# The order of one attention chunk on TensorE and VectorE: spreading first, tables apart from additions

## The chip, the cores and the metric

The kernel runs on one core of a Trainium2 chip. The metric is device time in microseconds (us) of one execution; less is better. The core has four compute engines that run their own programs and meet only through semaphores: TensorE (PE; PEld is its weight load), VectorE (DVE), ScalarE (ACT) and GpSimd (POOL). SyncE (SP) issues transfers and waits. An instruction that waits for a semaphore holds everything that stands behind it in its engine's program.

## The reference, cut to what matters

Four layers follow one another on 3125 nodes with 256 features: a relational graph layer, a mixture of experts, a two-layer graph attention, and a second mixture of experts. The change touches the attention alone, which runs `gat_conv` twice over 50,000 edges that are sorted by destination:

```
def gat_conv(x, src, dst, W, a_src, a_dst, b):
    h = (x @ W).reshape(N, HEADS, HEAD_DIM)              # 8 heads of 32
    alpha_s = jnp.einsum('nhc,hc->nh', h, a_src)
    alpha_d = jnp.einsum('nhc,hc->nh', h, a_dst)
    e = alpha_s[src] + alpha_d[dst]
    e = jnp.where(e > 0, e, NEG_SLOPE * e)
    m = jax.ops.segment_max(e, dst, num_segments=N)
    ex = jnp.exp(e - m[dst])
    denom = jax.ops.segment_sum(ex, dst, num_segments=N)
    alpha = ex / (denom[dst] + 1e-16)
    msg = h[src] * alpha[:, :, None]
    out = jax.ops.segment_sum(msg, dst, num_segments=N)
    return out.reshape(N, HEADS * HEAD_DIM) + b
```

## The kernel before

The edges stand in 196 blocks of 256. A step joins one block to one tile of 128 destination nodes; a block that straddles two tiles is used in two steps, so there are 221 steps. Steps go in chunks of 8: 28 chunks, the last of which has 5 steps. This is done for layer 0 and again for layer 1.

GpSimd (`pool_gat`, L1416) gathers the projected rows of the source nodes, two indirect transfers of 128 rows for each block, 392 for a layer, into a ring of 25 blocks. It waits for room in the ring on `w_ok`, which VectorE raises once for each weighed step. SyncE waits for each landing and raises `ld_ok` (L781).

The loops of the three other engines are software pipelined by hand over three chunks: in one turn, c is the oldest chunk, n = c + 1, q = c + 2.

ScalarE: `scores(q)` copies the source scores of eight steps (L1452) once the last block of the chunk has landed; then it takes the exponential of the rescaling factor `fc` (L1469), widens the chunk's one-hot matrices (L1460), takes the exponential of the edge scores (L1472) and issues the loads for a later chunk.

TensorE, in this order: `scores(q)`, two transposes (L1483); `products(c, 4, 8)`, the weighted sums of steps 4 to 7 of the oldest chunk (L1523 and L1524; each of the two fp32 matmuls is two passes); `expand(n)`, 16 small matmuls (L1494) that spread the tables of the tiles over their edges, each with an address from a register; `maxima(q)`, two transposes back (L1502) and 16 small matmuls (L1511); `products(n, 0, 4)`. Product j writes bank j % 4, so product 4 waits for the addition of step 0.

VectorE, in this order: `tables(n)` (L1578 to L1589, then the five casts and subtractions of `thirds`, L1551 to L1559, the last of which raises `sp_ok` for `expand`), woven operation by operation with `adds(c, 0, 4)` (L1606), which add the products of the first four steps to the sums; one copy of `across(q)` (L1633); the scan of `ends(q)` (L1618), which reads what `scores(q)` left in its bank; then `weights_of(n)` (L1668 to L1684), which waits for `expand(n)`, woven with the rest of `ends(q)` (L1622, which waits for the transposes back, then `thirds` again); one addition of step 4; `weigh(n)` (L1694), eight multiplications of gathered rows by their weights, woven with the rest of `adds(c, 4, 8)` and with `values(q)` (L1641 to L1659); `open_sums(n)` (L1708) rescales the tile's sum. `weave` takes one operation from each of its chains in turn.

After the last chunk of layer 0, VectorE goes on with the denominators (L1735) and the second projection.

Of the kernel before, what the change touches and what calls it, by code (L numbers as in the profile page):

```python
# [11 lines left out]
ALU = mybir.AluOpType  # L12
# [16 lines left out]
CH = 8  # L29
# [36 lines left out]
def weave(*chains):  # L66
    for _ in turns_of(*chains):
        pass


def none():
    return iter(())
# [13 lines left out]
def build(nc, a, out):  # L86
    with ExitStack() as ctx:
# [207 lines left out]
        n = 2 * R * D  # L295
# [1067 lines left out]
        def steps_of(c):  # L1363
            return min(CH, SU - c * CH)
# [111 lines left out]
        def pe_gat(L):  # L1476
            def scores(c):
                k = L * NCH + c
                ten.wait_ge(as_ok, CH * (k + 1))
                if c:  # L1480
                    ten.wait_ge(sm_ok, k)
                for n in range(2):
                    t = ten.transpose(B[7][0:8 * CH, n * P:(n + 1) * P], AS[c % 2][:, n * 8 * CH:(n + 1) * 8 * CH], ident[:, :])  # L1483
                t.then_inc(sc_ok, 1)

            def expand(c):
                b, k = c % 2, L * NCH + c
                ten.wait_ge(sp_ok, k + 1)
                ten.wait_ge(d_ot[b], 16 * (L * NCH // 2 + c // 2 + 1))
                if c:  # L1490
                    ten.wait_ge(ee_ok, k)
                for j in range(CC):
                    t = TB[:, bass.ds(to_.at(c * CH + j // 2), 48)]
                    mm = ten.matmul(B[4 + j % 2][:, 48 * (j // 2):48 * (j // 2) + 48], OT[b][:, j * P:(j + 1) * P], t,  # L1494
                                    start=True, stop=True)
                return mm

            def maxima(c):
                b, k = c % 2, L * NCH + c
                ten.wait_ge(scan_ok, k + 1)  # L1500
                for n in range(2):
                    t = ten.transpose(B[7][:, EW + n * 8 * CH:EW + (n + 1) * 8 * CH], SC[:, n * P:(n + 1) * P],  # L1502
                                      ident[0:8 * CH, 0:8 * CH])
                t.then_inc(back_ok, 1)
                ten.wait_ge(d_ob[b], 16 * (L * NCH // 2 + c // 2 + 1))
                ten.wait_ge(sb_ok, k + 1)
                if c:
                    ten.wait_ge(vv_ok, k)
                for j in range(CC):
                    n = 25 * (j // 2)  # L1510
                    mm = ten.matmul(B[6][:, n:n + 25], OHb[b][:, j, :], SB[:, j, 0:25], start=(j % 2 == 0), stop=(j % 2 == 1))  # L1511
                mm.then_inc(mx_ok, 1)

            def products(c, j0, j1):
                b, k = c % 2, L * NCH + c
                for j in range(j0, min(j1, steps_of(c))):
                    n, t = j % 4, SU * L + c * CH + j
                    ten.wait_ge(w_ok, CH * k + j + 1)
                    if j == 0:
                        ten.wait_ge(oh_ok, k + 1)  # L1520
                    if c * CH + j > 3:
                        ten.wait_ge(ad_ok, t - 3)
                    ten.matmul(B[n][:, 0:MSG], OH[b][:, 2 * j, :], WG[:, j, 0, :], start=True, stop=False)  # L1523
                    mm = ten.matmul(B[n][:, 0:MSG], OH[b][:, 2 * j + 1, :], WG[:, j, 1, :], start=False,  # L1524
                                    stop=True)
                return mm

            for i in range(-2, NCH):
                c, n, q = i, i + 1, i + 2
                c_on, n_on, q_on = (0 <= k < NCH for k in (c, n, q))  # L1530
                if q_on:
                    scores(q)
                if n_on:
                    to_.load(n * CH)
                if c_on:
                    products(c, 4, 8).then_inc(pr_ok, 1)
                if n_on:
                    expand(n).then_inc(spread_ok, 1)
                if q_on:
                    maxima(q)  # L1540
                if n_on:
                    products(n, 0, 4).then_inc(pr_ok, 1)
# [22 lines left out]
        def dve_gat(L):  # L1565
# [10 lines left out]
            def tables(c):  # L1576
                mx = mo_.at(c * CH)
                v = after_own(vec.tensor_tensor(ln_, M[:, bass.ds(mx, 8 * CH)], tad[:, bass.ds(mo_.at(c * CH), 8 * CH)],  # L1578
                                                ALU.add), state["max"])
                yield  # L1580
                v = leaky(ln_, ln_, v)
                yield
                if c:
                    f = dv.put(vec.tensor_tensor(lo_, Mo, tad[:, bass.ds(mo_.at(c * CH), 8)], ALU.add))
                    yield
                    f = leaky(lo_, lo_, f)
                    yield
                    vec.wait_ge(dv.sem, f)
                    vec.tensor_tensor(fc, lo_, ln_[:, 0:8], ALU.subtract).then_inc(f_in, 1)  # L1589
                    vec.wait_ge(spread_ok, L * NCH + c)  # L1590

                def place(t):
                    o = TB[:, bass.ds(tb_.at(c * CH), 48 * CH)].rearrange("p (n c) -> p n c", c=48)
                    return o[:, :, 8 + 16 * t:16 + 16 * t]

                yield from thirds(place, heads_of(ln_), heads_of(tmid), sp_ok, v)

            def adds(c, j0, j1):
                for j in range(j0, min(j1, steps_of(c))):
                    t = SU * L + c * CH + j  # L1600
                    if c or j:
                        vec.wait_ge(ad_ok, t)
                    if j == 0 and "rescaled" in state:
                        vec.wait_ge(dv.sem, state["rescaled"])
                    o = ACC[:, bass.ds(ao_.at(c * CH + j), MSG)]
                    ins = vec.tensor_tensor(o, o, B[j % 4][:, 0:MSG], ALU.add)  # L1606
                    if j < 4:
                        ins.wait_op(pr_ok, 2 * (L * NCH + c) + 1, "sem-ge")
                    else:
                        ins.wait_op(pr_ok, 2 * (L * NCH + c + 1), "sem-ge")  # L1610
                    ins.then_inc(ad_ok, 1)
                    yield
# [17 lines left out]
            def across(c):  # L1630
                k = L * NCH + c
                la = laT[:, c * CC:(c + 1) * CC].rearrange("p (s o) -> p s o", o=1)
                dv.put(vec.tensor_copy(SB[:, :, 8:9], la))  # L1633
                yield
# [52 lines left out]
            def weigh(c):  # L1687
                k = L * NCH + c
                gv_.load(c * CH)
                vec.wait_ge(x_ok, k + 1)  # L1690
                for j in range(CH):
                    gm = block_at(gv_.at(c * CH + j))[:, :, 0:MSG].rearrange("p a (h c) -> p a h c", c=HW)
                    ex = EX[c % 2].rearrange("p (a s) h -> p a s h", a=2)[:, :, j, :].rearrange("p a (h o) -> p a h o", o=1)
                    vec.tensor_tensor(WG[:, j].rearrange("p a (h c) -> p a h c", c=HW), gm, ex.to_broadcast([P, 2, 8, HW]),  # L1694
                                      ALU.mult).then_inc(w_ok, 1)
                    if j == 1:
                        ao_.load(c * CH)
                    if j == 3 and c + 1 < NCH:
                        tb_.load((c + 1) * CH)
                    yield  # L1700
# [16 lines left out]
            for i in range(-2, NCH):  # L1717
                c, n, q = i, i + 1, i + 2
                c_on, n_on, q_on = (0 <= k < NCH for k in (c, n, q))
                weave(tables(n) if n_on else none(), chain(adds(c, 0, 4) if c_on else none(), across(q) if q_on else none()))  # L1720
                scan = ends(q) if q_on else none()
                if L and i == -2:
                    for g in range(NGR):
                        t = slice(g * GT, g * GT + GT)
                        vec.tensor_tensor(X[:, t, :], X[:, t, :],
                                          bb2[1].rearrange("p (o c) -> p o c", o=1).to_broadcast([P, GT, D]), ALU.add)
                weave(islice(scan, 1))
                weave(weights_of(n) if n_on else none(), scan)
                late = adds(c, 4, 8) if c_on else none()
                weave(islice(late, 1))  # L1730
                weave(chain(turns_of(weigh(n) if n_on else none(), late), open_sums(n) if n_on else none()),
                      values(q) if q_on else none())
# [655 lines left out]
```

## Time and profile before

| | |
|---|---|
| median of 3 runs | 2679.35 us (2676.32 to 2682.38) |
| the profiled execution | 2677.93 us |
| its span, first to last instruction | 2676.1 us |
| mean granted clock of TensorE | 0.837 of 2.4 GHz |
| busy share: PE, DVE, ACT, POOL | 72%, 58%, 34%, 52% |
| first to last gather of attention, layer 0 | 1306.3 to 1812.9 us |
| first to last gather of attention, layer 1 | 1909.0 to 2414.5 us |

The profile is one execution. The 1.8 us between its time and its span lie outside the instructions. Busy shares are averages over stages that have different limits; the two attention layers take some 557 us each of the span, and only they matter here. In the rows, the name of a line number is that of the kernel before; `banks` is PSUM, and `xn`, `nrmT` and `arena` are SBUF.

### The profile page before, as it was taken

To read this page: it belongs to the slowest core of one execution; us is meant where nothing else is said; L and a number is where in the kernel's file an instruction comes from. 1 tells how busy PE (TensorE), PEld (TensorE's weight loads), DVE (VectorE), ACT (ScalarE), POOL (GpSimd) and SP (SyncE) were. 2 spreads that over 40 slices of the span, in tenths; PEclk is the share of its full clock that TensorE was granted. 3 is DMA by queue.
4 is the path that set the end of the run, shared out by engine and by line. 5 is a ranking of instruction groups with operands and counts; after the bars stand their busy time and mean duration, and the time that the engine had idled before them with its cause. 6 is when DMAs were issued, how large, how long until landed. Compare 5 with 4: busy or idle time off the path is not lost.

```text
span 2676.1 us, 37834 instructions
## 1 busy us (share of the span) xinstructions
PE 1923.5 (72%) x10306; PEld 1533.7 (57%) x10306; DVE 1565.4 (58%) x5038; ACT 922.5 (34%) x2028; POOL 1390.1 (52%) x1415
## 2 busy tenths in 40 slices
PE   7999766666666699996456666665456666765799
PEld 5888644444445699996345545554344455554477
DVE  5200134333436655556467887888467887888744
ACT  4344499996001244443211111111311111112522
POOL 1100277777770243332377777771477777772233
PEclk9999977877775799998778887887768888887899
DMA  5444577776333799996455555551455555551000
GB/s 208 197 198 189 198 239 246 235 240 192 104 104 104 247 353 351 353 351 217 155 159 163 170 174 160 174 175 33 134 159 159 175 176 159 176 174 32 1 24 25
DMA packets 207423, 473.88 MB, mean 177 GB/s; under 512 B 33230, under 2 KB 100370, under 8 KB 200750
## 3 DMA queue, kind: packets, MB, share of 16 engines
q0 software_dynamic: 63520, 179.35, 23.4%
q1 hardware_dynamic: 112878, 190.07, 19.8%
q10 hardware_dynamic: 30816, 101.99, 10.6%
q8 instruction: 92, 1.51, 0.2%
q14 instruction: 117, 0.96, 0.1%
HBM read 367.19 MB, written 104.90 MB: 176 GB/s over the span
## 4 chain that ended last, share of the span: by engine, by line
PE 38%; POOL 27%; issue 14%; DVE 13%; DMA 4%; DVEq 1%; POOLq 1%; ACT 1%; SPq 0%; ACTq 0%
POOL arena L1416 15%; POOL arena L774 12%; PE banks L421 10%; PE banks L1209 8%; PE banks L1221 3%; PE banks L1523 3%; PE banks L1524 2%; DMA arena<-ht,srcT 2%; DVE arena L1694 2%; DVE arena L1606 2%; PE banks L1375 1%; DMA arena<-tr,idx1T 1%; PE banks L1494 1%; PE banks L2113 1%; DVE arena L1659 1%
## 5 line engine op out<-in xcount | busy, mean ns | idle before, releaser
L1416 POOL DMA_INDIRECT arena<-ht,srcT x784 | 775.6, 989 | 312.4 <-issue 232.9
L774 POOL DMA_INDIRECT arena<-tr,idx1T x392 | 375.0, 957 | 327.1 <-DMA tr<-arena 207.9
L802 PE MATMUL banks<-arena 128*128 x884 | 318.7, 517 | 186.4 <-SPq L781 172.9
L1523 PE MATMUL banks<-arena,XT 128*128 128x264 f32 x884 | 365.1, 503 | 105.7 <-DVE arena L1694 72.7
L802 PEld LDWEIGHTS banks<-arena 128*128 128x128 f32 x884 | 212.5, 257 | 292.4 <-issue 258.8
L1524 PE MATMUL banks<-arena,XT 128*128 128x264 f32 x884 | 337.1, 470 | 0.0
L1694 DVE TENSOR_TENSOR arena<-arena,nrmT 128x528 f32<-128x528 f32 x448 | 312.8, 700 | 20.2 <-ACT nrmT L1472 19.9
L1523 PEld LDWEIGHTS banks<-arena,XT 128*128 128x128 f32 x884 | 206.2, 247 | 171.0 <-DVE arena L1694 84.3
L421 PE MATMUL banks<-parts 128*128 128x512 f32 x1200 | 276.1, 392 | 4.7 <-DVE parts L381 4.7
L825 DVE TENSOR_TENSOR X<-X,banks 128x256 f32 x221 | 91.5, 414 | 312.2 <-PE banks L802 311.3
L421 PEld LDWEIGHTS banks<-parts 128*128 128x128 f32 x1200 | 226.8, 189 | 52.6 <-issue 5.3
L1524 PEld LDWEIGHTS banks<-arena,XT 128*128 128x128 f32 x884 | 215.8, 244 | 52.8
L1209 PE MATMUL banks<-arena 128*128 128x128 f32 x2080 | 244.5, 275 | 0.7 <-DMA arena<-in_L_ffn_w_dram 0.7
L1209 PEld LDWEIGHTS banks<-arena 128*128 128x128 f32 x2080 | 239.0, 193 | 0.9 <-DMA arena<-in_L_ffn_w_dram 0.9
L1452 ACT COPY xn<-arena 128x16 f32 x448 | 54.4, 202 | 487.3 <-SPq L781 480.4
L1606 DVE TENSOR_TENSOR arena<-arena,banks 128x264 f32 x442 | 188.3, 426 | 11.2 <-PE banks L1524 1.0
L433 ACT COPY arena<-banks 128x512 f32<-128x512 f32 x200 | 116.9, 587 | 161.2 <-PE banks L421 156.2
L1098 POOL DMA_INDIRECT ys<-arena x65 | 64.9, 999 | 189.4 <-DVE arena L1277 189.4
L1483 PE MATMUL banks<-ident,xn 128*64 128x128 f32 x112 | 24.9, 307 | 186.8 <-ACT xn L1452 186.7
L816 DVE TENSOR_SCALAR arena<-iorow,dlT,nrmT 128x128 f32<-128x128 f32 x442 | 136.4, 360 | 31.8 <-PE banks L421 31.8
L750 ACT ACTIVATE arena<-iorow,dlT 128x128 bf16<-128x128 f32 x448 | 133.8, 387 | 11.3 <-ACT arena L741 11.3
L1483 PEld LDWEIGHTS banks<-ident,xn 128*64 128x64 f32 x112 | 8.5, 115 | 208.9 <-ACT xn L1452 154.5
(364 smaller groups left out, 3109.8 us busy)
## 6 DMA issues: line engine op xcount, KB each, us to landing
arena<-in_L_ffn_w_dram SPq DMA_DIRECT2D x195, 512.0 KB, 6.0
tr<-arena SPq DMA_DIRECT2D x50, 1024.0 KB, 3.9
XT<-otd ACTq DMA_DIRECT2D x52, 512.0 KB, 4.0
arena<-ohd ACTq DMA_DIRECT2D x52, 512.0 KB, 5.8
arena<-dld ACTq DMA_DIRECT2D x28, 512.0 KB, 5.0
otd<-arena ACTq DMA_DIRECT2D x28, 512.0 KB, 4.8
ohd<-arena ACTq DMA_DIRECT2D x28, 512.0 KB, 3.1
arena<-ht,srcT POOLq DMA_INDIRECT x784
```

The costliest lines, as they stand in the source:

```text
L421: mm = ten.matmul(B[b][:, :], x[c][:, k, :], w[:, k, 2 * j:2 * j + 2, :].rearrange("p r d -> p (r d)"), start=(n == 0), stop=(n == 5))
L433: act.copy(stage[:, i % 2, j * 512:(j + 1) * 512], B[j % 6][:, :]).then_inc(ev_ok, 1)
L750: v = ac.put(act.activation(OHs[b][:, j * P:(j + 1) * P], iorow[:, :], ACT.Abs, scale=-1.0, bias=dlT[:, q:q + 1]))
L774: pool.indirect_dma_start(Gr[:, o:o + D], None, TR, bass.IndirectOffsetOnAxis(ap=idx1T[:, q:q + 1], axis=0)).then_inc(d_g[b % NG], 16)
L802: mm = ten.matmul(B[n][:, 0:D], OHr[:, n, h, :], Gr[:, h * D:][:, bass.ds(o, D)], start=(h == 0), stop=(h == 1))
L816: vec.tensor_scalar(OHr[:, n, h, :], iorow[:, :], dlT[:, q:q + 1], nrmT[:, q:q + 1], ALU.is_equal, ALU.mult).then_inc(oh_r, 1)
L1209: mm = ten.matmul(B[bank][:, h * P:(h + 1) * P], W[b][:, k, h * P:(h + 1) * P], xTt[c][:, k, :], start=(k == 0), stop=(k == 1))
L1416: pool.indirect_dma_start(Gall[:, o:o + ROW], None, HT[L], bass.IndirectOffsetOnAxis(ap=srcT[:, q:q + 1], axis=0)).then_inc(d_g[b % NG], 16)
L1523: ten.matmul(B[n][:, 0:MSG], OH[b][:, 2 * j, :], WG[:, j, 0, :], start=True, stop=False)
L1524: mm = ten.matmul(B[n][:, 0:MSG], OH[b][:, 2 * j + 1, :], WG[:, j, 1, :], start=False, stop=True)
L1606: ins = vec.tensor_tensor(o, o, B[j % 4][:, 0:MSG], ALU.add)
L1694: vec.tensor_tensor(WG[:, j].rearrange("p a (h c) -> p a h c", c=HW), gm, ex.to_broadcast([P, 2, 8, HW]), ALU.mult).then_inc(w_ok, 1)
```

## The change

TensorE's turn begins with the load of its address registers and `expand(n)`; `scores(q)` and `products(c, 4, 8)` follow it. VectorE weaves `tables(n)` with `across(q)` alone, and `adds(c, 0, 4)` follow as a chain of their own. `weigh` of the last chunk does its 5 steps instead of 8, and the last of them raises `w_ok` by 4, so that the count stays. ScalarE, GpSimd and SyncE keep their programs.

```diff
@@ pe_gat
             for i in range(-2, NCH):
                 c, n, q = i, i + 1, i + 2
                 c_on, n_on, q_on = (0 <= k < NCH for k in (c, n, q))
+                if n_on:
+                    to_.load(n * CH)
+                    expand(n).then_inc(spread_ok, 1)
                 if q_on:
                     scores(q)
-                if n_on:
-                    to_.load(n * CH)
                 if c_on:
                     products(c, 4, 8).then_inc(pr_ok, 1)
-                if n_on:
-                    expand(n).then_inc(spread_ok, 1)
                 if q_on:
                     maxima(q)
                 if n_on:
@@ dve_gat, weigh(c)
-                for j in range(CH):
+                for j in range(steps_of(c)):
...
                     vec.tensor_tensor(WG[:, j].rearrange("p a (h c) -> p a h c", c=HW), gm, ex.to_broadcast([P, 2, 8, HW]),
-                                      ALU.mult).then_inc(w_ok, 1)
+                                      ALU.mult).then_inc(w_ok, 1 + CH - steps_of(c) if j + 1 == steps_of(c) else 1)
@@ dve_gat, the loop
-                weave(tables(n) if n_on else none(), chain(adds(c, 0, 4) if c_on else none(), across(q) if q_on else none()))
+                weave(tables(n) if n_on else none(), across(q) if q_on else none())
+                weave(adds(c, 0, 4) if c_on else none())
                 scan = ends(q) if q_on else none()
...
                 weave(islice(scan, 1))
                 weave(weights_of(n) if n_on else none(), scan)
                 late = adds(c, 4, 8) if c_on else none()
                 weave(islice(late, 1))
```

## Rows read from the trace of the kernel before

**Rows 1.** The page's chain of work that ended last, shares by line.

```profile
POOL arena L1416 15%; POOL arena L774 12%; PE banks L421 10%; PE banks L1209 8%; PE banks L1221 3%; PE banks L1523 3%; PE banks L1524 2%; DMA arena<-ht,srcT 2%; DVE arena L1694 2%; DVE arena L1606 2%; PE banks L1375 1%; DMA arena<-tr,idx1T 1%; PE banks L1494 1%; PE banks L2113 1%; DVE arena L1659 1%
```

**Rows 2.** Line 1416, layer 0: ns min/median/max, first and last start; idle until, us, times.

```profile
L1416 POOL DMA_INDIRECT arena<-ht,srcT x392: 949/954/1478, 1306.3 to 1812.9; - x196
...
  DVE arena L1694: 0.6, 2
```

**Rows 3.** Line 1578, first operation of a VectorE turn, chunks 2 to 27, layers 0 and 1.

```profile
L1578 DVE TENSOR_TENSOR arena<-arena x26: 224/224/227, 1384.5 to 1844.7; 128x64 f32 x26
...
L1578 DVE TENSOR_TENSOR arena<-arena x26: 224/225/227, 1988.3 to 2444.9; 128x64 f32 x26
```

**Rows 4.** Timeline of VectorE, turn of chunk 26, layer 0: start, us, what [idle before].

```profile
1827.13 0.23 DVE L1578 TENSOR_TENSOR arena<-arena 128x64 f32 x1
...
1829.41 0.16 DVE L1589 TENSOR_TENSOR arena<-arena 128x8 f32<-128x8 f32 x1
...
1830.45 0.19 DVE L1559 CAST arena<-arena 128x64 f32 x1
...
1833.11 0.29 DVE L1668 TENSOR_TENSOR xn<-banks,xn 128x128 f32<-128x128 f32 x1 [1.88 <-PE banks L1494]
1833.37 0.29 DVE L1622 TENSOR_TENSOR xn<-banks,laT 128x128 f32<-128x128 f32 x1
...
1844.73 0.22 DVE L1578 TENSOR_TENSOR arena<-arena 128x64 f32 x1
```

**Rows 5.** Timeline of TensorE, the same turn.

```profile
1827.92 0.68 PE L1523 MATMUL banks<-arena,XT 128*128 128x264 f32 x2 [1.56 <-DVE arena L1606]
...
1831.56 1.51 PE L1494 MATMUL banks<-arena,XT 128*128 x16
1833.00 0.33 PE L1502 MATMUL banks<-ident,xn 64*128 64x64 f32 x2
```

**Rows 6.** Timeline of TensorE, turn of chunk 23, layer 0.

```profile
1772.58 0.41 PE L1483 MATMUL banks<-ident,xn 128*64 128x128 f32 x2 [3.25 <-ACT xn L1452]
1773.33 0.80 PE L1523 MATMUL banks<-arena,XT 128*128 128x264 f32 x2 [0.35 <-issue]
...
1778.65 0.56 PE L1494 MATMUL banks<-arena,XT 128*128 x16
```

**Rows 7.** Timeline of TensorE, turn of chunk 0, layer 0.

```profile
1346.85 0.64 PE L1483 MATMUL banks<-ident,xn 128*64 128x128 f32 x2 [12.95 <-ACT xn L1452]
1347.75 2.22 PE L1494 MATMUL banks<-arena,XT 128*128 x16 [0.27 <-issue]
...
1354.55 1.25 PE L1523 MATMUL banks<-arena,XT 128*128 128x264 f32 x2 [1.06 <-DVE arena L1694]
...
1360.82 0.61 PE L1524 MATMUL banks<-arena,XT 128*128 128x264 f32 x2
```

**Rows 8.** Timeline of VectorE, turn of chunk 0, layer 0: first and last of the tables.

```profile
1336.84 0.23 DVE L1578 TENSOR_TENSOR arena<-arena 128x64 f32 x1
...
1338.35 0.45 DVE L1559 CAST arena<-arena 128x64 f32 x1
```

**Rows 9.** Stretches of chunk 26: length, busy PE, PEld, DVE, ACT, POOL, PEclk, DMA, GB/s.

```profile
1827.90:1831.50 3.60, 3.58 (x16) 3.04 (x17) 3.09 (x14) 1.90 (x2) 0.00 (x0) 1.00 0.00 0
1833.50:1837.30 3.80, 0.58 (x16) 0.51 (x16) 3.43 (x16) 0.31 (x1) 0.00 (x0) 0.72 0.00 0
1837.30:1842.00 4.70, 4.64 (x11) 3.62 (x12) 4.70 (x17) 0.00 (x0) 0.00 (x0) 0.50 0.00 0
```

**Rows 10.** Timeline of VectorE at the end of layer 0.

```profile
1850.85 0.29 DVE L1668 TENSOR_TENSOR xn<-banks,xn 128x128 f32<-128x128 f32 x1 [2.60 <-PE banks L1494]
...
1856.89 3.17 DVE L1694 TENSOR_TENSOR arena<-arena,nrmT 128x528 f32<-128x528 f32 x5
...
1860.76 2.71 DVE L1606 TENSOR_TENSOR arena<-arena,banks 128x264 f32 x5 [0.35 <-PE banks L1524]
1863.61 0.34 DVE L1735 TENSOR_SCALAR arena<-arena 128x208 f32<-128x208 f32 x1
```

## The prediction

> **What bounds the kernel now.** I read the chain of work that ended last first. The gather of the two attention layers, line 1416, is its largest entry [rows 1]; the reader is to see that a POOL line leads it and not the PE or DVE lines that the change edits. The view of that line then gives the pace: in layer 0, 392 gathers from 1306.3 to 1812.9 us, (1812.9 - 1306.3) / 391 = 1.296 us each, and only 0.6 us of it waiting for VectorE to free ring space [rows 2]. A chunk of 8 of the 221 steps needs 392 x 8 / 221 = 14.19 gathers, so it takes 18.39 us to fetch. Next the first operation of VectorE's turns: from chunk 2 to chunk 27 there are 25 turns, (1844.7 - 1384.5) / 25 = 18.41 us each in layer 0 and (2444.9 - 1988.3) / 25 = 18.26 us in layer 1 [rows 3]. The loop runs at the pace of the gather.
>
> How much slack has it? The turn of chunk 26 began when all its data had long landed (the last gather started at 1812.9). Call its start T: 1827.13. It lasts until 1844.73, 17.60 us [rows 4]. So the loop's own time is 17.6 and the slack 18.39 - 17.60 = 0.8 us a turn. An edit that makes a turn shorter gains nothing but at the layers' ends; one that makes it over 0.8 us longer is paid 50 times.
>
> Inside the turn, two waits of VectorE on TensorE matter: L1668 waits 1.88 us for the expansion, and L1622, the second operation of the weave that follows, needs the transposes back [rows 4]. TensorE starts products 4 to 7 at T + 0.79, the expansion at T + 4.43, the transposes at T + 5.87 [rows 5]; L1622 starts at T + 6.24. From L1622 to the next turn are 1844.73 - 1833.37 = 11.36 us, VectorE's own work, which the change leaves alone [rows 4].
>
> **The change, part by part.** What moves is the chain up to L1622. Before, products 4 to 7 could start as soon as VectorE had made its first addition, and ran beside the tables. Now they stand behind the expansion, which stands behind all of the tables, and the transposes back still stand behind the products. VectorE issues in order: L1668 may be ready early, but L1622 comes next in the unchanged weave, and everything after it waits with it.
>
> Tables: chunk 0 shows them without additions, from 1336.84 to 1338.35 and the last cast, 0.2 us, so 1.7 us [rows 8]; later chunks have three more small operations of 0.16 us [rows 4], with their hand-over 0.5 us. I take 2.2 us, not under 2.0 nor over 2.5.
>
> Expansion: the trace has it three ways. Behind products at full clock 1.51 us [rows 5], behind products at half clock 0.56 us [rows 6], and behind an idle TensorE 2.22 us [rows 7]. The first two had products in front, during which the sequencer could work out the sixteen addresses; now it is held by the wait for the tables and has nothing in front. I take 2.2 and keep 0.56 for the range.
>
> Scores: 0.4 to 0.64 us [rows 6, 7]; 0.6, since they follow the same idle time. The chunk's data are no later than that: the gather no longer sets the pace.
>
> Products 4 to 7: eight pairs of passes. At full clock they take 1831.56 - 1827.92 = 3.64 us [rows 5, 9]. At half clock (1.2 GHz) seven take 1360.82 - 1354.55 = 6.27 us, so eight take 7.2 [rows 7]. In chunk 23, where the clock fell just after their start and rose again within them, they took 1778.65 - 1773.33 = 5.32 us [rows 6]. Which applies? Before, there are two breaks in a turn. After the transposes TensorE is busy for only 0.58 of 3.80 us, and the products behind that run at a granted 0.50 [rows 9]; this is the long break. The other, ahead of products 4 to 7, is 1.56 us [rows 5] and mostly leaves the clock at 1.00 [rows 9]. Now the second break grows too: from the end of products 0 to 3, past T + 2.2, to T + 5, with nothing in it but small matmuls and two transposes. It looks like the long one, so I let the products begin at half clock and recover within the burst: 5.7 us, a little above rows 6, where the first pair still ran fast.
>
> The Trainium skill, "TensorE: Matmul & The Clock Gate", section "Why this matters for your kernels", asks that matmul bursts be free of idle gaps between them, because a gap brings the lower clock back. By that rule the products pay half clock and the sum is the one below; without it the first rival's sum holds. Rows 9 agree with it for the break that exists today.
>
> Transposes back and hand-overs: 0.33 us and 0.04 to L1622 [rows 4, 5], with the hand-over from the tables 0.5 in all.
>
> L1622 then starts at T + 2.2 + 2.2 + 0.6 + 5.7 + 0.5 = T + 11.2 instead of T + 6.24, and the turn lasts 11.2 + 11.4 = 22.6 us. That is more than the gather's 18.39: GpSimd gets to wait for ring space, and the loop sets the pace.
>
> Additions 0 to 3 on their own: five of them take 2.71 us [rows 10], so four take 2.2; tables and additions together 4.4 instead of 3.5 us (1827.13 to the end of the last cast) [rows 4]. This costs nothing as long as VectorE waits for L1622 until T + 11.2; with that cover gone it is 0.9 us a turn. The wait at L1668 goes away, 1.88 us, and L1622's takes its place.
>
> Last chunk: three multiplications less, 3 x 3.17 / 5 = 1.9 us a layer [rows 10], on the path because nothing follows but the additions. Against it, in that last turn the addition of step 4, which stands ahead of the multiplications, waits for slower products. Together between -4.5 us (also 2.6 us of wait gone [rows 10]) and +2; I take -0.5 a layer. ScalarE and the transfers keep their order, and no queue is passed but TensorE's.
>
> Sum: layer 0, 25 x (22.6 - 18.41) = +105; layer 1, 25 x (22.6 - 18.26) = +108; ends -1. On the profiled execution's 2677.9 us that is 2890 us. It lies 1.4 us below the median of the runs, which changes nothing at this size.
>
> **The rivals.**
> - *The clock holds.* Products at 3.6 us and scores at 0.4: L1622 at T + 8.9, turn 20.3, 25 x (1.9 + 2.0) = +98: 2775 us. For it: the second break of today mostly leaves the clock up. Against it: the break grows beyond the first one's length.
> - *The expansion comes in a burst* of 0.56 us: turn 20.95, +131: 2808 us. For it: half of today's turns could show it, whenever something slow stands in front. Against it: rows 7, where the wait was right ahead. The same page of the Trainium skill, section "Architectural detail: the array is 16x 32x32, not 1x 128x128", says that TensorE's deep queue pulls weight loads ahead of running matmuls; by that rule the expansion is nearer 0.56, and rows 5 to 7 show all three cases.
> - *Half clock throughout*: products 7.2, turn 24.2, +290: 2965 us.
> - *Not slower: the transposes come in time.* If L1622 started by T + 18.39 - 11.36 = T + 7.0, the gather would go on setting the pace, and only the ends would gain: 1.9 and 1.7 us a layer, 2671 us. For that the products would have to be done within 7.0 - 2.2 - 2.2 - 0.6 - 0.5 = 1.5 us, or with a burst of an expansion within 3.1 us; they take 3.64 at full clock. It decides only if the tables or the expansion are far shorter than every row.
>
> **How the numbers follow.** The forecast 0.57 (turns of 21.6 to 23.6 us, 2840 to 2940), the clock holds 0.15, the burst 0.12, half clock throughout 0.07, not slower 0.06, something near no change 0.03. The range reaches down to the full-clock case and up a little beyond the forecast's own: 2775 to 2945; it leaves out the case that is not slower, the half clock throughout, and parts of the others, some 2 in 10. A measurement tells about 0.2% (5 us) from no change. Faster 0.06, same 0.03, slower 0.91.
>
> **What would show it.** Right: L1578's turns at 22 to 23 us; L1622, not L1668, with an idle time of 5 us or more in front, put down to TensorE; the expansion starting 2.2 us after L1578 and taking 2.2 us; line 1416 waiting for L1694 by tens of us; the granted clock at half under products 4 to 7; five L1694 in the last chunk. Wrong: turns still near 18.4 us, the gather without waits, or L1622 starting right behind L1668, which would mean that the products fit ahead of it.

## The result, and the profile after

The change makes the kernel slower: 2868.5 us median of 8 runs (2867.21 to 2872.36) against 2679.19 us of the kernel before on the same chip (8 runs, 2676.32 to 2685.11), a ratio of 1.0705 [1.0693, 1.0717]; the bracket is a 95% interval. One run below, one of the three with the filled break, fell into a slow state (3440.69 us, mean granted clock 0.616), and its ratio leaves that run out. The profiled execution took 2867.77 us, its span 2866.0 us, 189.9 more than the 2676.1 of before. The mean granted clock fell from 0.837 to 0.810. Line numbers from about 1536 to 1719 are one lower than before: L1577 opens a turn (L1578 before), L1605 adds, L1621 is the first operation that needs the transposes back, L1693 multiplies.

The page's chain that ended last, shares by line:

```profile
POOL arena L774 11%; PE banks L421 10%; PE banks L1209 8%; PE banks L1523 5%; PE banks L1524 5%; PE banks L1494 4%; PE banks L1221 3%; POOL arena L1416 3%; DVE arena L1693 3%; DVE arena L1658 2%; DVEq L696 2%; PE banks L1375 1%; DVE arena L1605 1%; DVEq L699 1%; PE banks L2113 1%
```

L1416 has fallen from 15% and first place [rows 1] to 3%; the products, the expansion, VectorE's multiplications and their chain take its place. So look next at the pace. First VectorE's turns, layer 0 and layer 1 (ns min/median/max, first and last start):

```profile
L1577 DVE TENSOR_TENSOR arena<-arena x26: 224/225/226, 1380.8 to 1935.8; 128x64 f32 x26
...
L1577 DVE TENSOR_TENSOR arena<-arena x26: 224/224/226, 2077.5 to 2633.4; 128x64 f32 x26
```

(1935.8 - 1380.8) / 25 = 22.20 us a turn and (2633.4 - 2077.5) / 25 = 22.24, where it was 18.41 and 18.26 [rows 3]. The turns between the second and the last chunk cost 555.0 - 460.2 = 94.8 us more in layer 0 and 555.9 - 456.6 = 99.3 more in layer 1. That is 194.1 of the 189.9; all else together gained 4.2, most of it before layer 0's chunk 2 (1384.5 - 1380.8 = 3.7).

The gather, layer 0, and what it sat idle for (us, times):

```profile
L1416 POOL DMA_INDIRECT arena<-ht,srcT x392: 949/953/1595, 1305.1 to 1884.1; - x196
...
  DVE arena L1693: 76.3, 21
```

It now waits 76.3 us for VectorE to free ring space, where it waited 0.6 [rows 2]: the loop holds the gather, not the gather the loop. Two lines of the list of waits (us in total, times, longest) over the turns of layer 0:

```profile
DVE xn L1621 <- PE banks L1502: 112.9, 25, 5.2
...
POOL arena L1416 <- DVE arena L1693: 76.3, 21, 8.7
```

VectorE waits 4.5 us in each of 25 turns for the transposes back. One turn shows why, that of chunk 6 in layer 0, VectorE first (start, duration, what, idle before):

```profile
1469.57 0.22 DVE L1577 TENSOR_TENSOR arena<-arena 128x64 f32 x1
...
1471.51 0.45 DVE L1558 CAST arena<-arena 128x64 f32 x1
1471.70 2.15 DVE L1605 TENSOR_TENSOR arena<-arena,banks 128x264 f32 x4
...
1480.94 0.29 DVE L1621 TENSOR_TENSOR xn<-banks,laT 128x128 f32<-128x128 f32 x1 [5.02 <-PE banks L1502]
...
1492.30 0.22 DVE L1577 TENSOR_TENSOR arena<-arena 128x64 f32 x1
```

TensorE, the same turn and then the head of the next one, which began at 1492.30:

```profile
1472.11 2.32 PE L1494 MATMUL banks<-arena,XT 128*128 x16 [4.49 <-DVE arena L1558]
1474.34 0.61 PE L1483 MATMUL banks<-ident,xn 128*64 128x128 f32 x2
1474.74 1.09 PE L1523 MATMUL banks<-arena,XT 128*128 128x264 f32 x2
...
1480.02 0.61 PE L1524 MATMUL banks<-arena,XT 128*128 128x264 f32 x2
1480.56 0.34 PE L1502 MATMUL banks<-ident,xn 64*128 64x64 f32 x2
...
1497.49 1.09 PE L1523 MATMUL banks<-arena,XT 128*128 128x264 f32 x2
...
1502.18 0.34 PE L1502 MATMUL banks<-ident,xn 64*128 64x64 f32 x2
```

With T for the start of the turn, 1469.57, the tables are done at T + 2.4 and the expansion starts at T + 2.54; it takes 2.32 us, the scores follow it, and only at T + 5.17 do products 4 to 7 begin, which could start at T + 0.79 before [rows 5]. They take 5.82 us in this turn (1474.74 to 1480.56) and 4.69 in the next; the two lengths alternate through layer 0. Single pairs show the clock: 1.09 us at the head, 0.61 at the end. The granted clock in the first turn (columns as in [rows 9]):

```profile
1474.70:1477.60 2.90, 2.90 (x9) 2.28 (x8) 0.86 (x2) 0.00 (x0) 2.23 (x3) 0.50 0.35 96
1477.60:1480.60 3.00, 3.00 (x11) 2.13 (x10) 0.00 (x0) 0.00 (x0) 2.39 (x3) 0.75 0.48 123
```

The products begin at 0.50, the lower level of 1.2 GHz, where the same products of before ran at 1.00 [rows 9]; the clock rises within them. The end of layer 0, VectorE (its last turn began at 1935.81):

```profile
1945.65 0.43 DVE L1605 TENSOR_TENSOR arena<-arena,banks 128x264 f32 x1 [2.68 <-PE banks L1524]
...
1954.47 0.35 DVE L1735 TENSOR_SCALAR arena<-arena 128x208 f32<-128x208 f32 x1
```

The denominators come 1954.47 - 1935.81 = 18.66 us after the last turn's start, against 1863.61 - 1844.73 = 18.88 before [rows 4, 10]. The three multiplications are gone, but the other five start at T + 10.6 instead of T + 9.3, behind the addition of step 4, which waits 2.68 us for products 4 to 7 (the line above). Together that leaves 0.2 us.

### The profile page after: what moved, and what is told of

The parts are those of the page before. It is cut to its first block, busy times and chain, and to the rows that moved or that the text cites. A ratio compares the mean times of both kernels' runs of the same rounds, so it can differ in the third digit from the quotient of the medians.

```text
span 2866.0 us, 37822 instructions
## 1 busy us (share of the span) xinstructions
PE 2035.5 (71%) x10306; PEld 1609.5 (56%) x10306; DVE 1578.9 (55%) x5032; ACT 921.6 (32%) x2028; POOL 1398.6 (49%) x1415
## 4 chain that ended last, share of the span: by engine, by line
PE 45%; DVE 21%; POOL 14%; issue 13%; DVEq 3%; DMA 2%; POOLq 1%; ACT 1%; SPq 0%; ACTq 0%
POOL arena L774 11%; PE banks L421 10%; PE banks L1209 8%; PE banks L1523 5%; PE banks L1524 5%; PE banks L1494 4%; PE banks L1221 3%; POOL arena L1416 3%; DVE arena L1693 3%; DVE arena L1658 2%; DVEq L696 2%; PE banks L1375 1%; DVE arena L1605 1%; DVEq L699 1%; PE banks L2113 1%
## 5 line engine op out<-in xcount | busy, mean ns | idle before, releaser
L1416 POOL DMA_INDIRECT arena<-ht,srcT x784 | 784.2, 1000 | 454.0 <-issue 224.3
L1523 PE MATMUL banks<-arena,XT 128*128 128x264 f32 x884 | 392.7, 537 | 70.1 <-DVE arena L1693 67.1
L1524 PE MATMUL banks<-arena,XT 128*128 128x264 f32 x884 | 350.8, 487 | 0.0
L1693 DVE TENSOR_TENSOR arena<-arena,nrmT 128x528 f32<-128x528 f32 x442 | 308.9, 700 | 19.6 <-ACT nrmT L1472 18.9
L1523 PEld LDWEIGHTS banks<-arena,XT 128*128 128x128 f32 x884 | 223.8, 271 | 132.5 <-DVE arena L1693 86.5
L1494 PE MATMUL banks<-arena,XT 128*128 x896 | 128.6, 215 | 237.4 <-DVE arena L1558 236.1
L1524 PEld LDWEIGHTS banks<-arena,XT 128*128 128x128 f32 x884 | 230.9, 261 | 61.3
L1494 PEld LDWEIGHTS banks<-arena,XT 128*128 128x128 bf16 x896 | 92.1, 103 | 289.8 <-issue 261.2
L1605 DVE TENSOR_TENSOR arena<-arena,banks 128x264 f32 x442 | 188.5, 426 | 32.4 <-PE banks L1524 7.0
L1472 ACT ACTIVATE nrmT<-xn 128x128 f32<-128x128 f32 x56 | 17.3, 309 | 545.8 <-DVE xn L1683 545.8
L1621 DVE TENSOR_TENSOR xn<-banks,laT 128x128 f32<-128x128 f32 x56 | 16.3, 291 | 236.4 <-PE banks L1502 236.4
```

What stands on the lines that cost most here:

```text
L1416: pool.indirect_dma_start(Gall[:, o:o + ROW], None, HT[L], bass.IndirectOffsetOnAxis(ap=srcT[:, q:q + 1], axis=0)).then_inc(d_g[b % NG], 16)
```

## The experiments

The theory at this point: the whole loss is the start of L1621, which now stands behind the tables, an expansion of 2.3 us and products that begin at half clock. The rivals are that another part of the change costs it, that the clock or the expansion is a bystander, or that L1621 itself is not what holds the turn. Each ratio below is against the kernel before, run beside it on the same chip.

**Which part of the change costs.** First the kernel after with TensorE's order of before.

```diff
-                if n_on:
-                    to_.load(n * CH)
-                    expand(n).then_inc(spread_ok, 1)
                 if q_on:
                     scores(q)
+                if n_on:
+                    to_.load(n * CH)
                 if c_on:
                     products(c, 4, 8).then_inc(pr_ok, 1)
+                if n_on:
+                    expand(n).then_inc(spread_ok, 1)
```

> The changed kernel with TensorE's order put back (scores, products 4 to 7, expansion); VectorE keeps the tables in one go ahead of the additions, and the last chunk its 5 steps. Theory (each turn is the chain up to the transposes back, plus 11.4 us): product 4 needs the first addition, which now stands behind 2.1 us of tables, so the products start at about T + 2.7 instead of T + 0.8, L1622 at about T + 8.1 at full clock and up to T + 9.1 where the longer break brings the half clock; turns 19.5 to 20.5 us, 2735 to 2785 us. Rival (TensorE's order is the whole cause, the order of tables and additions is free): turns at the gather's 18.4 us, about 2675 us.

Measured 2781.37 us, ratio 1.0385 [1.0364, 1.0405]. VectorE's turns of layer 0:

```profile
L1578 DVE TENSOR_TENSOR arena<-arena x26: 224/224/227, 1382.4 to 1891.6; 128x64 f32 x26
```

TensorE's first product in one of them:

```profile
1467.23 0.85 PE L1523 MATMUL banks<-arena,XT 128*128 128x264 f32 x2 [4.34 <-DVE arena L1606]
```

The stretch of its products 4 to 7, columns as in [rows 9]:

```profile
1467.20:1472.70 5.50, 5.47 (x22) 4.33 (x23) 1.88 (x4) 0.33 (x1) 4.28 (x5) 0.69 0.41 107
```

Turns of (1891.6 - 1382.4) / 25 = 20.37 us. With VectorE's new order alone the products wait 4.34 us for the first addition, which now stands behind the tables, and then run at a mean granted clock of 0.69 instead of the 1.00 of [rows 9]: 102 us lost. The other half, the kernel before with TensorE's new order and nothing else (the diff above the other way round):

> The kernel before with TensorE's new order alone; tables and additions stay woven, the last chunk weighs 8 steps. Theory: the tables end at T + 3.5 instead of T + 2.1, the expansion and all behind it move by about 1.3 us, turns 23.3 to 23.6 us, 2920 to 2940 us: slower than the changed kernel, for which the tables in one go are a help. Rival (VectorE's new order is what costs): near 2680 us. Rival (VectorE's order makes no difference): as the changed kernel, 2868 us.

Measured 2962.94 us, ratio 1.1060 [1.1038, 1.1081]; the turns:

```profile
L1577 DVE TENSOR_TENSOR arena<-arena x26: 224/224/227, 1381.5 to 1978.7; 128x64 f32 x26
```

(1978.7 - 1381.5) / 25 = 23.89 us a turn; the time is 23 us above what was expected. The expansion starts 1.3 us later than in the kernel after, as expected, but products 4 to 7 take some 5.7 us in every turn instead of 5.82 and 4.69 by turns, which is most of the 23. TensorE's order is the more harmful part, 283 us on its own. Given that order, making the tables in one go saves 2962.94 - 2868.5 = 94 us; given the order of before it costs 102. The two edits are not additive: each moves the same start of the products.

The third part, the last chunk's five steps, alone in the kernel before:

```diff
-                for j in range(CH):
+                for j in range(steps_of(c)):
...
-                                      ALU.mult).then_inc(w_ok, 1)
+                                      ALU.mult).then_inc(w_ok, 1 + CH - steps_of(c) if j + 1 == steps_of(c) else 1)
```

> The kernel before with the last chunk's 5 multiplications instead of 8 as the only change. Theory: the three lie on the path of each layer's end, 3 x 0.63 us twice: 2675 us, 3.8 us less. Rival (hidden behind TensorE's products of the last chunk): no difference.

Measured 2681.43 us (11 runs) beside 2680.28, ratio 1.0008 [0.9999, 1.0017]: no difference. VectorE in the last turn of layer 0:

```profile
1854.20 0.43 DVE L1708 TENSOR_TENSOR arena<-arena 128x264 f32 x1
1857.69 0.43 DVE L1606 TENSOR_TENSOR arena<-arena,banks 128x264 f32 x1 [3.06 <-PE banks L1524]
```

TensorE in the same turn, the first pair of the last chunk's own products:

```profile
1850.85 1.25 PE L1523 MATMUL banks<-arena,XT 128*128 128x264 f32 x2 [3.97 <-DVE arena L1694]
```

VectorE is done sooner and then waits 3.06 us for the last chunk's own products, where it waited 0.35 [rows 10], and the denominators of this execution come 20.1 us after the turn's start instead of 18.88. Their first pair takes 1.25 us, as the pairs at half clock of [rows 7] and not the 0.68 of [rows 5]: the multiplications were hidden behind them. In layer 1 of the same execution these products ran at a mean granted clock of 0.78, in layer 0 at 0.65, where it was 0.69 and 0.72 before; in layer 1 the last addition starts 1.0 us earlier than before, in layer 0 1.2 us later. The clock of the products decides here, not the multiplications.

**Is it the wait of L1621, and what is in it?** In the kernel after, the two transposes back are taken out of `maxima(q)` and put ahead of products 4 to 7:

```diff
-            def maxima(c):
-                b, k = c % 2, L * NCH + c
+            def turn_back(c):
+                k = L * NCH + c
...
                 t.then_inc(back_ok, 1)
+
+            def maxima(c):
+                b, k = c % 2, L * NCH + c
...
                 if q_on:
                     scores(q)
+                    turn_back(q)
                 if c_on:
                     products(c, 4, 8).then_inc(pr_ok, 1)
```

> The changed kernel with the two transposes back (L1502) moved ahead of products 4 to 7, behind the scores; the 16 small matmuls of the maxima stay behind the products. Theory: L1622 starts at about T + 6.7 instead of T + 10.8, but the products start at T + 6.6 and end at T + 12, and the addition of step 4, which stands ahead of the multiplications, waits for them; from that addition to the next turn are 8.9 us, so turns of 20.5 to 21.3 us and 2785 to 2825 us. Rival (the wait of L1622 is the whole loss): turns at the gather's pace, about 2680 us.

Measured 2828.81 us, ratio 1.0556 [1.0535, 1.0577]. Its turns:

```profile
L1581 DVE TENSOR_TENSOR arena<-arena x26: 224/224/226, 1379.1 to 1915.5; 128x64 f32 x26
```

VectorE in the turn that began at 1464.84:

```profile
1471.50 0.29 DVE L1625 TENSOR_TENSOR xn<-banks,laT 128x128 f32<-128x128 f32 x1 [0.39 <-PE banks L1502]
...
1476.62 0.43 DVE L1609 TENSOR_TENSOR arena<-arena,banks 128x264 f32 x1 [2.44 <-PE banks L1527]
```

The operation that waited 5.02 us now waits 0.39 (it is L1625 here), at T + 6.66. But the turn only falls to 21.46 us, a little less than expected: the addition of step 4 is next in line and waits 2.44 us for the same products, and these end at T + 12.4 on average instead of T + 12. The lateness is that of the products, whichever operation meets it first.

Putting VectorE's `weights_of(n)` wholly ahead of the scan's second half tries the other side, useful work in the wait:

```diff
-                weave(weights_of(n) if n_on else none(), scan)
+                weave(weights_of(n) if n_on else none())
+                weave(scan)
```

> The changed kernel with VectorE's weave of the edge weights and the rest of the scan taken apart: all of the weights first, then L1622 and what follows it. Theory: the weights and their exponential run while L1622 would wait, so behind the transposes only L1622, the five casts and subtractions (now one by one, 0.3 us each) and the additions remain: turns 0.6 to 1.0 us shorter, 2818 to 2838 us. Rival (L1622 is not what holds VectorE, or the casts one by one cost what the weights save): 2868 us.

Measured 2836.93 us, ratio 1.0577 [1.0561, 1.0593], turns of 21.58 us. VectorE in one of them:

```profile
1479.32 0.29 DVE L1621 TENSOR_TENSOR xn<-banks,laT 128x128 f32<-128x128 f32 x1 [3.10 <-PE banks L1502]
```

The wait shrinks to 3.10 us, and the turn by 0.6. This order of VectorE's shortens it and does not remove it.

**What the half clock costs.** The kernel after with seven constant matmuls in the break, ahead of the wait for the tables (they write bank 4, which the expansion then overwrites):

```diff
-                ten.wait_ge(sp_ok, k + 1)
-                ten.wait_ge(d_ot[b], 16 * (L * NCH // 2 + c // 2 + 1))
                 if c:
                     ten.wait_ge(ee_ok, k)
+                    for _ in range(7):
+                        ten.matmul(B[4][:, :], ident[:, :], dlT[:, :], start=True, stop=True)
+                ten.wait_ge(sp_ok, k + 1)
+                ten.wait_ge(d_ot[b], 16 * (L * NCH // 2 + c // 2 + 1))
```

> The changed kernel with seven matmuls of constants (128x128 by 512 columns, into the bank that the expansion overwrites) in TensorE's break ahead of the expansion; results are unused. Theory: the products 4 to 7 run at half clock for most of their time because of that break; with the break filled they begin at full clock and take 3.6 to 4.2 us instead of 5.3: turns of 20.4 to 21.2 us, 2780 to 2820 us, although TensorE does 3 us more in a turn. Rival (the products are slow for another reason, or the expansion alone brings the half clock): 2868 us or slower.

Measured 2776.74 us, ratio 1.0361 [1.0334, 1.0389]. TensorE in the turn that began at 1460.98:

```profile
1460.39 4.88 PE L1491 MATMUL banks<-dlT,ident 128*128 128x512 f32 x11
1465.11 0.78 PE L1496 MATMUL banks<-arena,XT 128*128 x16
...
1466.04 0.61 PE L1525 MATMUL banks<-arena,XT 128*128 128x264 f32 x2
...
1469.69 0.33 PE L1504 MATMUL banks<-ident,xn 64*128 64x64 f32 x2
```

The stretch of its products 4 to 7, columns as in [rows 9]:

```profile
1465.95:1469.65 3.70, 3.70 (x18) 2.94 (x16) 0.86 (x2) 0.00 (x0) 2.85 (x3) 1.00 0.43 114
```

The turns of layer 0:

```profile
L1579 DVE TENSOR_TENSOR arena<-arena x26: 224/225/227, 1379.0 to 1890.8; 128x64 f32 x26
```

The fillers are twice as long as thought, since each is two passes (0.44 us each), so the expansion starts at T + 4.2 instead of T + 2.5. It then has matmuls in front and takes 0.56 to 0.85 us, and the products begin at T + 5.1 as in the kernel after. The one thing left that differs is their clock: 1.00 throughout, 3.6 us instead of 5.3. The turn is 20.47, 1.73 us shorter, 92 us in all. The rule weighed in the prediction, that idle gaps between matmul bursts bring the lower clock back (the Trainium skill, "TensorE: Matmul & The Clock Gate", section "Why this matters for your kernels"), agrees with this trace: with the gap filled the products ran at 1.00.

**What the expansion costs.** The kernel after with the sixteen addresses fixed in the program instead of taken from registers; it then reads other tiles' tables, so that only its time counts:

```diff
-                    t = TB[:, bass.ds(to_.at(c * CH + j // 2), 48)]
+                    t = TB[:, 48 * (j // 2):48 * (j // 2) + 48]
```

> The changed kernel with the 16 small matmuls of the expansion reading the tables at fixed places instead of at addresses from registers; the edge scores are then those of the wrong tiles, and only the time is of use. Theory: behind the wait for the tables the expansion takes 2.3 us because its addresses are worked out one by one then; without them it takes 0.6 to 1.2 us, and turns are 20.9 to 21.5 us, 2805 to 2835 us. Rival (the small matmuls and their weight loads are slow at half clock): 2.0 us or more remain, 2855 to 2868 us.

Measured 2771.09 us, ratio 1.0338 [1.0320, 1.0357], some 35 us better than expected. TensorE in the turn that began at 1688.72:

```profile
1691.16 0.57 PE L1494 MATMUL banks<-arena,XT 128*128 128x48 bf16 x16 [4.25 <-DVE arena L1558]
...
1691.80 0.64 PE L1523 MATMUL banks<-arena,XT 128*128 128x264 f32 x2
...
1697.14 0.33 PE L1502 MATMUL banks<-ident,xn 64*128 64x64 f32 x2
```

The turns of layer 0:

```profile
L1577 DVE TENSOR_TENSOR arena<-arena x26: 224/226/227, 1384.0 to 1893.2; 128x64 f32 x26
```

The expansion waits for the same tables with the same idle TensorE in front and takes 0.57 us here (0.57 to 0.82 over the turns), not 2.32: what was slow in it is that its addresses come from registers. The products are as long as before, 1697.14 - 1691.80 = 5.34 us. The turn is 20.37, 1.83 us shorter, 97 us in all.

Both at once, fixed addresses (again other tiles' tables) and four fillers instead of seven:

> The changed kernel with two terms of the sum taken out together: fixed addresses in the expansion (the edge scores are then those of the wrong tiles, and only the time is of use) and four matmuls of constants in TensorE's break ahead of it. Theory (the turn is the chain up to L1622 plus 11.4 us, the terms add up): tables 2.4, expansion 0.6 to 0.7, scores 0.4, products 3.6 to 4.3 and 0.5 for the rest: L1622 at T + 7.2 to T + 8.3, turns of 18.6 to 19.7 us, 2690 to 2750 us. Rival (something else of the new order costs as well): the two gains measured alone, about 95 us each, don't add up, 2770 us.

Measured 2678.51 us, ratio 0.9984 [0.9975, 0.9994]. TensorE in the turn that began at 1451.43:

```profile
1449.64 3.60 PE L1491 MATMUL banks<-dlT,ident 128*128 128x512 f32 x8
1453.71 0.57 PE L1496 MATMUL banks<-arena,XT 128*128 128x48 bf16 x16 [0.48 <-DVE arena L1560]
...
1454.35 0.61 PE L1525 MATMUL banks<-arena,XT 128*128 128x264 f32 x2
...
1458.01 0.34 PE L1504 MATMUL banks<-ident,xn 64*128 64x64 f32 x2
```

The turns of layer 0:

```profile
L1579 DVE TENSOR_TENSOR arena<-arena x26: 224/226/227, 1377.0 to 1842.9; 128x64 f32 x26
```

The turn is (1842.9 - 1377.0) / 25 = 18.64 us: 22.20 - 1.73 - 1.83 = 18.64, so the two terms add up, and they return 3.56 of the 3.79 us that a turn had lost. The rest, 0.23 a turn in layer 0 and 0.31 in layer 1, is made good outside these turns (that of chunk 2 begins at 1377.0 instead of 1384.5, and the denominators of layer 0 come 15.5 us after the last turn's start instead of 18.88), which is why the time comes out at that of before.

**How much slack the turn had.** The kernel before with two idle operations of VectorE, 200 columns each, chained ahead of every turn from chunk 0 on:

```diff
+        pad = take(200)
...
+                if 0 <= i:
+                    for _ in range(2):
+                        vec.wait_ge(dv.sem, dv.put(vec.memset(pad, 0.0)))
```

> The kernel before with two more VectorE operations (memsets of 200 columns into unused space, each waiting for the one before) at the head of every turn from chunk 1 on, 0.5 to 0.6 us a turn. Theory (the gather sets the pace and a turn has 0.8 us of slack): only the turns at the layers' ends show them, 2 to 6 us: 2681 to 2685 us. Rival (every microsecond of VectorE's turn counts): 56 x 0.55 = 31 us, 2710 us.

Measured 2710.88 us, ratio 1.0110 [1.0091, 1.0128]. VectorE's turns in layer 0:

```profile
L1579 DVE TENSOR_TENSOR arena<-arena x26: 225/225/258, 1385.9 to 1856.1; 128x64 f32 x26
```

The pads ahead of one turn:

```profile
1460.22 0.56 DVE L1723 MEMSET arena<- 128x200 f32 x2
1461.04 0.24 DVE L1579 TENSOR_TENSOR arena<-arena 128x64 f32 x1 [0.26 <-DVE arena L1723]
```

The pads cost some 0.8 us a turn (1461.04 - 1460.22), no more than the predicted slack, and yet the turn grew to 18.81 us. Two turns in a row, of 18.31 and 19.28 us, show its two kinds, by the stretch of products 4 to 7 and the expansion (columns as in [rows 9]):

```profile
1461.80:1465.70 3.90, 3.87 (x24) 3.28 (x24) 3.11 (x14) 2.00 (x2) 2.99 (x4) 1.00 0.39 112
1480.10:1485.70 5.60, 5.56 (x26) 4.44 (x27) 3.11 (x14) 2.00 (x2) 4.08 (x6) 0.70 0.41 112
```

In both, the products start at T + 0.79; in the second the clock falls under them. Read turn by turn, 48 of the 50 turns with pads start their products within T + 0.85. In 25 of them the products run at 1.00 and the turn lasts 18.51 us on average; in 23 they are partly at half clock and it lasts 19.21. The kernel before has 19 turns in which the products start that early: all of them run at 1.00 and last 17.78 us on average. So the loop's own turn is 17.78, the slack 18.41 - 17.78 = 0.63 us in layer 0 and 0.48 in layer 1, and the pads exceed it by 0.1 to 0.3 us. The larger part of the loss is the half clock, 0.70 us in nearly half of the turns. The likely way to it is that the pads also lengthen TensorE's break, since the products wait for an addition that stands behind the pads; no run varied that break alone in the kernel before.

**The end of a layer.** Three attempts on the kernel before with five steps, to make the five steps pay. The last turn's expansion between products 5 and 6:

```diff
+                last = n == NCH - 1
                 if c_on:
-                    products(c, 4, 8).then_inc(pr_ok, 1)
+                    first = products(c, 4, 6 if last else 8)
...
                 if n_on:
                     expand(n).then_inc(spread_ok, 1)
+                if last:
+                    products(c, 6, 8).then_inc(pr_ok, 1)
```

> The kernel before with the last chunk's 5 steps, and in the last turn of a layer alone the expansion put between products 5 and 6 of the older chunk. Theory: there the expansion starts when the tables end (T + 3.5) instead of T + 4.4, and the addition of step 4 still finds its products early enough: 0.6 to 0.9 us less in each layer's last turn, 2673 to 2674 us, 5 us less than before. Rival (the last turn waits for products 6 and 7 as long as it gains): as with the five steps alone, 2675 us.

Measured 2677.50 us, ratio 0.9992 [0.9983, 1.0001], not told from no change. TensorE's expansion in the last turn of layer 0:

```profile
1847.40 2.42 PE L1494 MATMUL banks<-arena,XT 128*128 x16 [0.86 <-DVE arena L1564]
```

It started from an idle TensorE and took 2.42 us, so it ended no sooner, at T + 6.1 as before. Then nine constant matmuls in the last turn, ahead of the last chunk's own products, to keep the clock up for them:

```diff
+                if n == NCH - 1:
+                    ten.wait_ge(vv_ok, (L + 1) * NCH)
+                    for _ in range(9):
+                        ten.matmul(B[6][:, :], ident[:, :], dlT[:, :], start=True, stop=True)
```

> The kernel before with the last chunk's 5 steps and, in each layer's last turn alone, nine matmuls of constants into an unused bank in TensorE's break ahead of the last chunk's products. Theory (the five steps alone gave nothing because the last products, at half clock after that break, gate the last additions): with the break filled they run at full clock and end as the multiplications do, each layer ends 1.5 to 3 us earlier: 2674 to 2677 us. Rival: as before, 2680 us.

Measured 2684.80 us, ratio 1.0009 [1.0000, 1.0019]: a failure, again through the two passes. TensorE in the last turn of layer 0:

```profile
1848.51 7.97 PE L1544 MATMUL banks<-dlT,ident 128*128 128x512 f32 x18
```

Nine took 7.97 us and stood in the products' way. The same with four:

> As the filled last turn, with four matmuls of constants instead of nine: nine took 8 us, two passes each, and held the last products back by 3.7 us; four take 3.5 us, the length of the break. Theory (half clock of the last products is what keeps the five steps from showing): the last chunk's products start at T + 10, pace with the multiplications at full clock, and the denominators start at about T + 17.5 instead of T + 18.2 to T + 20.1: 2 us a layer, 2676 to 2679 us where before is 2680. Rival (the products wait for something else): no difference from the five steps alone, and the last products still end at T + 16.

Measured 2676.42 us (11 runs) beside 2680.72, ratio 0.9988 [0.9979, 0.9997]. TensorE at the end of layer 0, in the turn that began at 1843.13:

```profile
1849.03 3.68 PE L1544 MATMUL banks<-dlT,ident 128*128 128x512 f32 x8
...
1853.16 0.71 PE L1523 MATMUL banks<-arena,XT 128*128 128x264 f32 x2 [0.45 <-DVE arena L1698]
```

VectorE in the same turn:

```profile
1857.22 0.43 DVE L1610 TENSOR_TENSOR arena<-arena,banks 128x264 f32 x1 [0.29 <-PE banks L1524]
...
1860.43 0.34 DVE L1739 TENSOR_SCALAR arena<-arena 128x208 f32<-128x208 f32 x1
```

The first pair of products takes 0.71 us, not 1.25, the wait for them is 0.29 instead of 3.06, and the denominators come 1860.43 - 1843.13 = 17.30 us after the turn's start instead of 18.88. That is 0.12% under the kernel before, less than the 0.2% that the prediction called tellable, and its interval overlaps with that of the split expansion.

## Why the prediction was right, and where not

The direction, the path and the size were right in the main: 2890 us predicted, 2868.5 measured. By its steps:

- **The bound moves from the gather to the loop**: right. The gather waits 76.3 us for L1693 in layer 0 instead of 0.6.
- **L1621 takes over from L1668's wait**: right, 4.5 us a turn, and the transposes ahead showed the products behind it.
- **Tables and expansion, 2.2 us each, and scores**: right. The expansion starts at T + 2.46 on average and takes 2.32; the products start at T + 5.08. Some of that is luck: the tables with their hand-over are longer than taken and the scores, some 0.4 us, shorter, and the two nearly cancel. The 0.9 us of separate additions is hidden, as predicted: VectorE still waits at L1621 after them.
- **Products 4 to 7 at 5.7 us, beginning at half clock**: the mechanism was right; this is the mis-sized term. They begin at 0.50 in each of the 50 turns, but the half clock lasts long in every other turn only: lengths near 5.82 and 4.69 us alternate (with one break in layer 1), 5.3 on average. 0.4 us less in 50 turns is 20 us, nearly the whole distance from 2890 to 2868.5.
- **Turn 22.6 us**: 22.20 and 22.24, by that term. From L1621 to the next turn 11.42 us against 11.4 taken.
- **The last chunk's multiplications lie on the path because only additions follow**: not so in the kernel before, where the last products at half clock hid them and five steps alone gave nothing. In the kernel after, the last products of layer 0 run at a granted 1.00 (1947.1 to 1952.9) and VectorE waits only 0.29 us for them behind its own work, so the multiplications are close to the path there; no run takes them back in. The term taken, -0.5 us a layer, stands against -0.2 in layer 0.
- **Slack of 0.8 us a turn**: somewhat too large, 0.63 and 0.48 by the mean of the 19 turns. What was missing is the clock: the pads that lengthened VectorE's turn brought the half clock into 23 of 48 turns. The sum did not use the slack, since it subtracts the measured 18.41 and 18.26; but pads of 0.8 us a turn were predicted at next to nothing and cost 30 us.
- **The rivals**: the clock does not hold of itself (what it would have given, turns of 20.3, is what the filled break reached: 20.47). The burst of an expansion does not come of itself (predicted turn 20.95, with fixed addresses 20.37). The prediction read the rule beside that rival, that TensorE's queue pulls weight loads ahead of running matmuls (the Trainium skill, "TensorE: Matmul & The Clock Gate", section "Architectural detail: the array is 16x 32x32, not 1x 128x128"), as putting the expansion nearer 0.56; here it took 2.32, and the measurement decides. The same wait with fixed addresses gave 0.57, so the addresses made the difference. Half clock throughout does not come either: the clock rises within the products. (By the prediction's own terms the turn of that rival is 24.1, not 24.2; its 2965 us follow from 24.1.) "Not slower" needs both terms gone and even then L1621 comes at T + 7.1, against the T + 7.0 that the prediction named as the point from which it decides: with both terms gone the time was that of before.

What stays open: why the long and the short stretch at half clock alternate from turn to turn. No run varied that alone; with TensorE's order alone, at turns of 23.89 us, they did not alternate.

## What to carry to other kernels

When one engine's order is rearranged so that a ready burst stands behind a waiting one, price not only the wait but what the waiting engine looks like when it goes on: here the clock (1.73 us a turn) and the addresses from registers, which cost more behind a wait than behind running matmuls (1.83), made up nearly all of the 3.79 us lost. Read a loop's slack from the mean of the turns that wait for nothing, and do not take an edit that nearly fits into it for free: here pads of 0.8 us cost another 0.7 in nearly half of the turns through TensorE's clock. And before counting a removed operation at the end of a stage, look for what else ends there: with five steps alone the last products, not the multiplications, set the end.

## What the runs showed of the hardware

- Sixteen matmuls of 48 columns whose addresses come from registers take 2.25 to 2.44 us when TensorE was held by a wait ahead of them and, in the kernel before, 0.56 to 1.78 behind running matmuls in 49 of 50 turns (2.32 in one); with fixed addresses they take 0.57 to 0.82 behind the same wait.
- The small matmuls of the expansion, 2.32 us of them ahead of the products, did not bring the clock up: the products behind them began at 0.50 in each of the 50 turns. With constant 512-column matmuls in the break they ran at 1.00.
- A constant fp32 matmul of 512 columns is two passes of 0.44 us at a granted 1.00, so nine of them are 18 instructions and 7.97 us.
